# Reordered start and layer turn in a three-layer kernel, with part of the normalisation moved to ScalarE and one set of statistics moved later

### What is the reference?

```python
def _ternary_linear(x, w):
    alpha = jnp.mean(jnp.abs(w))
    w_t = jnp.sign(w) * (jnp.abs(w) > 0.5 * alpha).astype(w.dtype)
    ...
    rms = jnp.sqrt(jnp.sum(x * x, axis=-1, keepdims=True)) / jnp.sqrt(jnp.asarray(d, x.dtype))
    return jnp.einsum('bsd,fd->bsf', x / (rms + EPS), w_q)       # w_q equals w_t

def _L0_ffn_ref(x, w_up, w_down):                               # 128 -> 512 -> 128
    h = jax.nn.gelu(_ternary_linear(x, w_up), approximate=False)
    return _ternary_linear(h, w_down)

def _L0_attn_ref(x, Wf, Wi, Wh):       # a gated linear recurrence over time, in log space:
    ...                                # h_t = sig(f_t) h_{t-1} + sig(i_t) g(h~_t), with h_0 = 0.5

x = x + 0.5 * _L0_ffn_ref(_layernorm(x), w_up, w_down)
x = x + _L0_attn_ref(_layernorm(x), Wf, Wi, Wh)
x = x + 0.5 * _L0_ffn_ref(_layernorm(x), w_up, w_down)
```

### Which lines change?

- Start: GpSimd builds the constants of the Gram matmul first, ahead of the first scales. The third and fourth group of layer 0 get scales of their own, of 8 powers each, where one call of 16 powers served both. VectorE splits the ternary function in two and takes statistics of groups 1 to 4 at later places.
- Turn to the RNN layer: TensorE does `gates(0)` and `turn(17)` before `gram(15)` and `down(15)`; ScalarE sums the squares of group 15 after the sigmoids of group 0; VectorE does `scan` ahead of `finish_ffn`.
- RNN layer: for 14 of its groups (2 to 15), ScalarE normalises two of four tiles, as x * rstd + shift, with a product `shift` added on GpSimd. The variance with eps and the negated mean are made by ScalarE (`rnn_moments`), no longer by GpSimd, and `rnn_scales` runs one step later.
- The statistics of the last layer's input are taken at step s - 24, where they were at step s - 18: for eight of the groups this is in the last FFN layer's steps.

```diff
         def links(l):
-            return {0: [(l, 0, 1), (l, 1, 1)] + [(l, g, 2) for g in range(2, groups, 2)],
+            return {0: [(l, g, 1) for g in range(4)] + [(l, g, 2) for g in range(4, groups, 2)],
...
+        def by_both(n):
+            return groups + 2 <= n < 2 * groups
...
             def rnn_scales(g):
-                pool.wait_ge(mv_done[1], g + 1)
-                eng.tensor_scalar(var_eps[1][:, g % 2, 0:TILES], mv[1][:, cols(g), 1], 1.0, LN_EPS,
-                                  ALU.mult, ALU.add).then_inc(var_set[1], 1)
-                eng.tensor_scalar(neg_mean[1][:, cols(g)], mv[1][:, cols(g), 0], -1.0, 1.0,
-                                  ALU.mult, ALU.mult).then_inc(var_set[1], 1)
                 pool.wait_ge(var_set[1], 2 * (g + 1))
                 eng.tensor_tensor(rstd[1][:, cols(g)], var_eps[1][:, g % 2, 0:TILES], minus_half[:],
                                   ALU.pow).then_inc(rstd_done[1], 1)
+                pool.wait_ge(rstd_done[1], g + 1)
+                eng.tensor_tensor(shift[:, cols(g)], neg_mean[1][:, cols(g)], rstd[1][:, cols(g)],
+                                  ALU.mult).then_inc(shift_done, 1)
...
-                for t in range(TILES):
+                for t in range(POOL_TILES if by_both(n) else TILES):
...
+            gram_constants()
             ln_roots(0, *links(0)[0])
             norm(0)
             ln_roots(1, *links(0)[1])
-            gram_constants()
             norm(1)
...
-                if 0 <= s - 12 < groups:
-                    rnn_scales(s - 12)
+                if 0 <= s - 13 < groups:
+                    rnn_scales(s - 13)
+                if k == 0:
+                    ln_roots(3, *links(0)[3])
...
+            def rnn_moments(g):
+                act.wait_ge(mv_done[1], g + 1)
+                if g >= 2:
+                    act.wait_ge(rstd_done[1], g - 1)
+                eng.activation(var_eps[1][:, g % 2, 0:TILES], mv[1][:, cols(g), 1], ACT.Copy, bias=LN_EPS).then_inc(var_set[1], 1)
+                eng.mul(neg_mean[1][:, cols(g)], mv[1][:, cols(g), 0], -1.0).then_inc(var_set[1], 1)
+
+            def norm_rest(n):
+                g = n - groups
+                act.wait_ge(shift_done, g + 1)
+                act.wait_ge(xt_ready, n - 1)
+                for t in range(POOL_TILES, TILES):
+                    c = g * TILES + t
+                    m = eng.activation(xn[:, n % 2, t, :], X[:, c, :], ACT.Identity, bias=shift[:, c:c + 1],
+                                       scale=rstd[1][:, c:c + 1])
+                m.then_inc(xn_act_ready, 1)
...
                 ffn(k, k + 1)
+                if k >= 12:
+                    rnn_moments(k - 12)
             act.preload_act_table(ACT.Sigmoid)
-            sum_squares(groups - 1)
             for r in range(groups):
                 for n in range(3):
                     gate(r, n)
                 if r + 1 < groups:
                     turned(groups + r + 1)
+                if r == 0:
+                    sum_squares(groups - 1)
+                if by_both(groups + r + 2):
+                    norm_rest(groups + r + 2)
+                if r + 4 < groups:
+                    rnn_moments(r + 4)
...
-            gram(groups - 1)
-            down(groups - 1)
             for r in range(groups):
                 gates(r)
                 if r >= 1:
                     turn_back(r - 1)
                 turn(groups + r + 1)
+                if r == 0:
+                    gram(groups - 1)
+                    down(groups - 1)
...
             weight_sum(1)
-            stats(0, 1)
             weight_limits()
+            ternary_below(0, up_raw[:].rearrange("p c d -> p (c d)"))
             scales(0, *links(0)[0])
             ternary(0, up_raw[:].rearrange("p c d -> p (c d)"), up_t)
+            stats(0, 1)
             mean_var(0, 1)
-            scales(1, *links(0)[1])
             stats(0, 2)
             mean_var(0, 2)
+            low_part(0)
+            scales(1, *links(0)[1])
+            ternary_below(1, down_raw[:])
+            ternary(1, down_raw[:], down_t)
             stats(0, 3)
             mean_var(0, 3)
-            low_part(0)
-            ternary(1, down_raw[:], down_t)
             scales(2, *links(0)[2])
-            stats(0, 4)
-            mean_var(0, 4)
             for s in range(0, 3 * groups + 2):
...
-                if k + 5 < groups:
-                    stats(0, k + 5)
-                    mean_var(0, k + 5)
+                if k + 4 < groups:
+                    stats(0, k + 4)
+                    mean_var(0, k + 4)
+                if 0 <= r - 1 < groups:
+                    scan(r - 1)
                 if not in_ffn:
                     finish_ffn(k, q)
-                if 0 <= r - 1 < groups:
-                    scan(r - 1)
                 if 0 <= r < groups:
                     candidate(r)
-                if 0 <= r - 2 < groups:
-                    stats(2, r - 2)
-                    mean_var(2, r - 2)
+                if 0 <= s - 24 < groups:
+                    stats(2, s - 24)
+                    mean_var(2, s - 24)
```

More of the change, by code:

```diff
@@ L19 @@
 XN_SPLIT = 4096.0
+POOL_TILES = 2
 OFF_DIAGONAL = -float(2 ** 60)
@@ L64, in build_macaron @@
         neg_mean = [sb(f"neg_mean{l}", [P, tiles]) for l in range(3)]
+        shift = sb("shift", [P, tiles])
         rstd = [sb(f"rstd{l}", [P, tiles]) for l in range(3)]
@@ L112, in build_macaron @@
         rstd_done = [sem(f"rstd_done{l}") for l in range(3)]
+        shift_done, xn_act_ready = sem("shift_done"), sem("xn_act_ready")
         xn_ready, xt_ready, xt_taken, hi_ready = sem("xn_ready"), sem("xt_ready"), sem("xt_taken"), sem("hi_ready")
@@ L347, in turn @@
                 pe.wait_ge(xn_ready, n + 1)
+                if by_both(n):
+                    pe.wait_ge(xn_act_ready, n - groups - 1)
                 if n >= 1:
@@ L487, in weight_limits, with ternary_below @@
                 dve.wait_ge(limit_done, 1)
-            def ternary(n, raw, out):
+            def ternary_below(n, raw):
                 if n:
@@ L492, in ternary @@
                 vec.tensor_scalar(below[:], raw, limit[:, 2 * n + 1:2 * n + 2], None, ALU.is_lt).then_inc(below_done, 1)
+            def ternary(n, raw, out):
                 dve.wait_ge(below_done, n + 1)
@@ L628, in _ @@
                     low_part(groups)
+                if k == 0:
+                    scales(3, *links(0)[3])
                 if k + 4 < groups and k % 2 == 1:
```

### What does the profiler show before the change?

How to read it: one execution, slowest core, us unless ns; L and a number is a source line. 1 busy time by engine, 2 the same in 40 slices (tenths; PEclk the granted TensorE clock), 3 DMA queues, 4 the chain that set the end, 5 groups by cost and what they waited for, 6 DMA issues and landing times.

```text
span 316.6 us, 7663 instructions
## 1 busy us (share of the span) xinstructions
PE 270.1 (85%) x2701; PEld 196.2 (62%) x2701; DVE 254.1 (80%) x795; ACT 217.1 (69%) x486; POOL 229.4 (72%) x418
## 2 busy tenths in 40 slices
PE   0366999999999998598888885967999999999983
PEld 0233887887788787254444442434878878878863
DVE  4458699999989995578999985389687887887873
ACT  1254798998998995335555452358889989989971
POOL 3897367977979774769999999694769779776131
PEclk9995999999999999959999998697999999999999
DMA  5960000000000000000000000000011111121122
GB/s 168 296 158 0 3 3 0 2 3 2 2 3 1 2 3 2 0 0 1 0 3 1 0 1 0 0 2 1 16 54 36 46 56 35 47 58 36 41 61 66
DMA packets 18037, 9.59 MB, mean 30 GB/s; under 512 B 592, under 2 KB 17872, under 8 KB 18000
## 3 DMA queue, kind: packets, MB, share of 16 engines
q1 hardware_dynamic: 16896, 8.39, 9.7%
q10 hardware_dynamic: 1104, 0.72, 0.8%
HBM read 4.92 MB, written 4.19 MB: 29 GB/s over the span
## 4 chain that ended last, share of the span: by engine, by line
PE 52%; DVE 19%; POOL 14%; ACT 7%; issue 5%; DMA 1%; POOLq 0%; DVEq 0%; ACTq 0%
PE Y L404 13%; PE U L369 8%; PE U L370 7%; PE G L391 7%; PE G L392 7%; POOL root L184 6%; DVE st L505 5%; PE T L351 4%; DVE hidden L564 4%; PE U L419 4%; POOL xn L207 3%; DVE mv L511 2%; ACT h_hi L275 2%; DVE cand L554 2%; PE G L386 2%
## 5 line engine op out<-in xcount | busy, mean ns | idle before, releaser
L207 POOL TENSOR_SCALAR xn<-X,neg_mean,rstd 128x128 f32<-128x128 f32 x192 | 84.1, 452 | 3.6 <-DVE rstd L518 0.7
L269 ACT ACTIVATE U<-U 128x1024 f32<-128x1024 f32 x64 | 65.5, 1024 | 30.9 <-PE U L370 30.6
L526 DVE SCALAR_TENSOR_TENSOR h_lo<-U,h_hi 128x1024 f16<-128x1024 f32 x64 | 77.9, 1217 | 2.0 <-ACT h_hi L275 1.9
L214 POOL TENSOR_TENSOR rms<-ssq,half 128x4 f32<-128x4 f32 x32 | 32.9, 1028 | 51.0 <-ACT square_junk L301 50.9
L275 ACT ACTIVATE h_hi<-U 128x1024 f16<-128x1024 f32 x64 | 65.9, 1030 | 1.0
L369 PE MATMUL U<-xt_hi,up_w 128*128 128x512 f16 x128 | 51.3, 400 | 12.9 <-DVE h_lo L526 7.0
L391 PE MATMUL G<-h_half,h_hi 128*128 128x128 f16 x512 | 61.1, 220 | 0.0
L392 PE MATMUL G<-h_lo,h_hi 128*128 128x128 f16 x512 | 61.0, 220 | 0.0
L404 PE MATMUL Y<-down_w,h_hi 128*128 128x128 f16 x512 | 60.6, 219 | 0.0
L404 PE MATMUL Y<-down_w,h_lo 128*128 128x128 f16 x512 | 60.6, 219 | 0.0
L392 PEld LDWEIGHTS G<-h_lo,h_hi 128*128 128x128 f16 x512 | 50.3, 98 | 3.9 <-issue 0.3
(11 more groups left out here) (69 smaller groups left out, 381.4 us busy)
## 6 DMA issues: line engine op xcount, KB each, us to landing
X<-in_L_attn_x SPq DMA_DIRECT2D x16, 256.0 KB, 5.3
out_x<-X SPq DMA_DIRECT2D x16, 256.0 KB, 2.3
up_raw<-in_L_ffn_w_up ACTq DMA_DIRECT2D x1, 256.0 KB, 4.2
down_raw<-in_L_ffn_w_down ACTq DMA_DIRECT2D x1, 256.0 KB, 5.0
gate_raw<-in_L_attn_Wh ACTq DMA_DIRECT2D x1, 64.0 KB, 4.6
gate_raw<-in_L_attn_Wi ACTq DMA_DIRECT2D x1, 64.0 KB, 4.3
gate_raw<-in_L_attn_Wf ACTq DMA_DIRECT2D x1, 64.0 KB, 4.3
```

Source lines behind the costliest of these rows:

```text
L207: m = eng.tensor_scalar(xn[:, n % 2, t, :], X[:, c, :], neg_mean[l][:, c:c + 1], rstd[l][:, c:c + 1], ALU.add, ALU.mult)
L269: eng.activation(U[part][:], U[part][:], ACT.Gelu, scale=1.0 / XN_SPLIT).then_inc(gelu_done, 1)
L526: vec.scalar_tensor_tensor(out=h_lo[:, F % 2, 2 * part:2 * part + 2, :], in0=U[part][:], scalar=H_SPLIT, in1=h_hi[:, F % 2, 2 * part:2 * p ...
```

### How fast was the old version?

| what | value |
| --- | --- |
| time, median of 3 runs | 316.09 us (315.79 to 317.27) |
| the profiled execution: time, span | 318.31 us, 316.6 us |
| TensorE busy | 270.1 us (85%) |
| VectorE busy | 254.1 us (80%) |
| GpSimd (POOL) busy | 229.4 us (72%) |
| ScalarE (ACT) busy | 217.1 us (69%) |
| mean granted TensorE clock | 0.96 |

### Faster or slower?

The edit saved 2.8% of the run time.

The changed kernel takes 307.14 us (median of 4 runs, 306.81 to 307.69), the kernel before in the same comparison 315.94 us. The ratio is 0.9715 (95% interval 0.9684 to 0.9745): faster by 2.9%, and 5 us short of the forecast. The ratios here leave disturbed runs out, so they need not be the quotient of two medians.

What follows compares the result with a forecast made beforehand. It saw waits at the start, the turn and the RNN layer, there with VectorE as limit and GpSimd next: 316.1 - 3 - 6 - 4 - 2.5 + 1.5 = 302 us, 8 in 10 between 295 and 309 us.

Steps and rivals of the forecast that it cites:

- Start: Before the first group's h_lo: constants moved ahead and a halved root shorten GpSimd's chain by 2.9 us; net gain 3 us.
- Turn: Entry to the RNN layer: gates(0) at about 121 us, group 1 fully under way at about 130.5 us; gain 6 us.
- RNN step: RNN layer: with VectorE and GpSimd relieved, TensorE and its copy bind at about 4.0 us, not 4.7; six steps give 4 us.
- Last RNN steps: End of the RNN layer, where 16-wide roots hold up inject: less GpSimd work gives 2.5 us.
- Costs: Eight sets of statistics falling into the last layer, 1 us, and ScalarE's moments in the first layer, 0.5 us.
- The feared way to slower: ScalarE's tiles, waiting for shift, delay sigmoids 0.6 us per RNN step; last layer slows; near 319 us; slower 0.04.

### Why was the prediction right or wrong?

The measured 307.14 us lies within 295 to 309 us, and the direction was right; the size was 8.8 us where 14 were forecast. The main cause of the outcome is the order of work at the start and at the turn to the RNN layer: with these two reorderings alone the kernel took 306.51 us, as fast as with the whole change. ScalarE's tiles alone (317.56 us) and the later statistics alone (316.97 us) brought nothing to the kernel before (315.91 us), and both together brought nothing on top of the two orders. The parts within each order were not run apart. A step below is the time from one copy of transposed tiles on ScalarE to the next.

- **Start, 3 us forecast: right in its mechanism, too small.** The constants left the chain and the third scales needed a root of 1.65 us where it was 2.92. In four profiles with the old start the first RNN copy stands at 115.13 us in the mean, in four with the new one at 110.99: 4.1 us. The forecast priced constants and root at 2.9 us, gave the statistics that leave the place ahead of h_lo no figure, and took off what the added scales of group 3 might cost. In the chain, the scales come 2.5 us earlier (19.41 us, not 21.95), and the statistics of one group stand between them and the first h_lo where two did (0.77 + 0.38 us less); the added scales do not show on the way to h_lo, which comes 3.7 us earlier.
- **Turn, 6 us forecast: near in sum, partly by luck.** The gates that started at 136.96 us were taken for those of group 1. They are group 2's: group 1's first sigmoid ran at 129.95 us, and only its last gate waited for the residual, until 133.16 us. That the sum of squares and the power no longer wait for `inject` and `rnn_scales` was right. The gates of group 2 start 9.04 us earlier now, of which 4.74 came from the start, so the order itself brought 4.3 us there. Another 2.1 us came from the clock: the step from group 2 to 3 took 6.49 us at a granted clock of 0.62 in the kernel before and takes 4.39 at 1.00 now. The forecast had no such term, and kernels with the old turn have also run that step in 4.39 us. Without these 2.1 us, and with the start at its mean of 115.13 us, the profiled span of before would be 313.8 us (an estimate), and the kernel's executions near its median have spans of 313.9 to 314.2. So the median of before most likely holds only the 4.3 us, and the term was 1.7 us too large against it.
- **RNN step, 4.0 us forecast in place of 4.7, six steps, 4 us: mis-sized.** The floor is 4.39 us. What failed is the list of what binds behind VectorE: it had three gates, a sigmoid and a copy, and left out that TensorE, in its program's order, does two sets of transposes (0.44 + 0.45 us) between its gates and the copy; the sigmoid is hidden behind them. The kernel before already ran at 4.39 us in the first steps after group 3, and only six steps were near 4.70. The changed kernel gained 1.5 us there in the profile, and 1.8 us against the kernel with the two orders alone. That both reliefs are needed for the pace to hold was shown: with the later statistics alone GpSimd fell behind at 4.63 us a step and reached the roots late (9.62 us from group 13 to 14), with ScalarE's tiles alone VectorE kept 4.70 us.
- **Last RNN steps, 2.5 us forecast: wrong, 0.6 us lost.** This is the step that failed outright. It took the 16-wide roots to hold up `inject`, and counted GpSimd's work as a load, not in its order. The trace of the kernel before has it the other way round (lines below): the root stands behind `inject`, and VectorE's reciprocal and scan wait for the root. Making the scales one step later put the last power and the new `shift` (1.25 us with the gap) between `inject` and the root, on the path inject, root, reciprocal, scan, transposes, copy. That ate what the two tiles had freed: the step from group 13 to 14 takes 8.24 us, where it was 7.69. With the root put ahead of the power and `shift` it fell to 6.86 us, and the kernel took 304.77 us.
- **Costs, 1.5 us forecast: about right in sum.** Of the 1 us for the statistics, the last layer pays 0.79 us in five steps of 6.0 to 6.4 us where it had 5.95. The 0.5 us for ScalarE's moments in the first layer do not show: with ScalarE's part alone the first RNN copy stood at 114.91 us, within the others' 114.45 to 115.86. The rest of the 1.08 us lost in the last layer is not explained by a part of the change.

The chain of waits of the kernel before in the last RNN steps (`hidden` is the scan):

```profile
188.27 1.23 POOL inject L225
...
190.32 2.91 POOL root L184
...
194.25 0.68 DVE hidden L564
```

Against the medians, then, the miss of 5.1 us is made of 3.1 us in the last RNN steps, 2.2 to 2.5 us in the RNN pace and 1.7 us in the turn, less 1.1 us by which the start was better and 0.4 us of costs; these add up to 0.4 to 0.7 us more than the miss, which is not resolved. The feared way to slower did not come: ScalarE's two tiles take 0.88 us while it would have waited for the next gates, and it still stands idle for 0.25 us before the first of them.

Of the Trainium skill, the page "TensorE: Matmul & The Clock Gate", section "Wait — 56ns, not 53.3ns?", says that matmuls of 512 columns start 426.7 ns apart at the lower clock and 215.7 ns at the full one. The changed kernel's trace agrees: those at 25.4 us, at a granted clock of 0.50, start 0.43 us apart, and those at 110.4 us, at 1.00, 0.22 us.

### What carries over to other kernels?

When a step is bound by one engine, write down the next engine's loop in its program's order, with every small instruction between the two ends, before pricing a relief: here the floor was 0.3 us below the old pace, not 0.7. Reliefs of two engines whose loads are nearly equal must be tested together, and the place to which work moves must be priced too: eight sets of statistics cost 0.79 us in the last layer. An order that puts the work of a finished layer behind the first work of the next carried, with a shorter start, the whole gain here. And two short operations moved by one step landed in front of a long one on the chain, for 1.25 us.

### What did the runs show of the hardware?

- In one comparison of 19, the executions of the kernel before fall in groups by mean granted clock: 315.59 to 315.91 us at 0.970 to 0.973, about 317 us at 0.966, and 318.33 to 318.42 us at 0.960 or 0.961. One program so differs by 2.8 us with no change in its order. Where the reduced stretch falls matters: the same RNN step took 6.49 us at a clock of 0.62 and 4.41 us at 0.92. The start, in the same order in four kernels, ended at 114.45 to 115.86 us. The Trainium skill, "TensorE: Matmul & The Clock Gate", section "What's actually happening", calls the number of matmuls that run at the lower clock from a kernel's start run-variable. No run here counts them, but the mean clock of one kernel does vary from run to run.
- GpSimd's power is slow by the element: 4 a partition take about 1.01 us, 8 take 1.65 to 1.67 us, 16 take 2.91 to 3.02 us, some 0.16 us for each one more. That is why the width of a root and its place count.
- Two normalised tiles of 128x128 take ScalarE 0.88 us in a row, as long as they take GpSimd.
